# Reordering the start of a perceiver kernel: keys first, queries in a pipeline, context sums last

**Profile.** The page is one execution under the profiler, slowest core; times in us unless marked ns, Lnnn a source line. Parts: engine busy times, 40 slices in busy tenths (PEclk is TensorE's granted clock), DMA queues, the critical chain, the costliest instruction groups (busy, mean ns, idle before and its releaser), DMA issues.

```text
span 735.0 us, 10181 instructions
## 1 busy us (share of the span) xinstructions
PE 683.1 (93%) x3474; PEld 515.3 (70%) x3474; DVE 539.7 (73%) x827; ACT 298.1 (41%) x559; POOL 334.6 (46%) x211
## 2 busy tenths in 40 slices
PE   7969899999999999999999989899888878999997
PEld 4565856758667586765865668778645657999997
DVE  3899879797897969979799743466566746666664
ACT  1633324507154270634605041165134543555552
POOL 0483393857939487593854011142100202544540
PEclk9989999999999999999999999899999999999999
DMA  9500000000000000000423260600700011354400
GB/s 320 208 0 2 1 14 2 1 0 15 1 0 0 0 14 0 0 0 0 155 78 126 92 294 1 285 1 0 283 18 0 1 40 42 135 175 150 148 21 14
DMA packets 12078, 48.49 MB, mean 66 GB/s; under 512 B 1808, under 2 KB 2064, under 8 KB 10768
## 3 DMA queue, kind: packets, MB, share of 16 engines
q1 hardware_dynamic: 10896, 46.34, 17.0%
q10 hardware_dynamic: 1152, 1.77, 0.7%
HBM read 47.84 MB, written 0.26 MB: 65 GB/s over the span
## 4 chain that ended last, share of the span: by engine, by line
PE 72%; DVE 16%; issue 4%; ACT 4%; POOL 2%; DMA 1%; DVEq 0%; SPq 0%; ACTq 0%; POOLq 0%
PE ps L1286 13%; PE ps L1265 8%; PE ps L1247 6%; PE ps L1463 6%; PE ps L1465 5%; PE ps L1464 5%; PE ps L1278 4%; PE ps L1279 4%; PE ps L1280 3%; PE ps L1401 2%; PE ps L1232 2%; PE ps L1446 2%; PE ps L1367 2%; PE ps L1269 2%; ACT P L674 2%
## 5 line engine op out<-in xcount | busy, mean ns | idle before, releaser
L406 POOL TENSOR_TENSOR psums<-psums,S 128x512 f32<-128x512 f32 x104 | 148.9, 1432 | 9.1
L1286 PE MATMUL ps<-S,V 128*128 128x512 f32 x256 | 128.9, 595 | 1.4 <-ACT S L528 1.4
L834 DVE SCALAR_TENSOR_TENSOR S<-ps,krstd,maskT 128x512 f32<-128x512 f32 x128 | 93.5, 741 | 28.5 <-POOL krstd L385 28.2
L824 DVE TENSOR_TENSOR M<-M,S 128x512 f32<-128x512 f32 x112 | 104.6, 934 | 0.4
L1278 PE MATMUL ps<-QH,KH 128*128 (+1 forms) x128 | 97.0, 758 | 2.0 <-DVE S L834 2.0
L1265 PE MATMUL ps<-wkv,ctxT 128*128 128x128 f32 x512 | 85.9, 296 | 0.2 <-ACT K L510 0.2
L414 POOL TENSOR_TENSOR KL<-K,KH 128x512 fp32r<-128x512 f32 x32 | 49.0, 1534 | 80.1 <-ACT K L510 80.1
L860 DVE TENSOR_TENSOR S<-S,ps 128x512 f32<-128x512 f32 x128 | 77.3, 682 | 11.0 <-PE ps L1299 11.0
L465 POOL TENSOR_TENSOR guL<-gu,guH 128x1408 fp32r<-128x1408 f32 x16 | 51.4, 3214 | 66.7 <-ACT guH L650 66.7
L528 ACT ACTIVATE S<-S 128x512 f32<-128x512 f32 x128 | 71.4, 622 | 7.4 <-DVE S L860 7.4
L1265 PEld LDWEIGHTS ps<-wkv,ctxT 128*128 128x128 f32 x512 | 68.3, 194 | 1.5 <-ACT K L510 1.0
(11 more groups left out here) (242 smaller groups left out, 1405.4 us busy)
## 6 DMA issues: line engine op xcount, KB each, us to landing
gu<-in_gu SPq DMA_DIRECT2D x16, 704.0 KB, 4.3
w<-in_w SPq DMA_DIRECT2D x1, 4608.0 KB, 13.6
dn<-in_down SPq DMA_DIRECT2D x12, 384.0 KB, 3.2
ctxT<-in_ctxT SPq DMA_DIRECT2D x8, 512.0 KB, 13.3
wo<-in_wo SPq DMA_DIRECT2D x2, 2048.0 KB, 10.8
d<-in_d SPq DMA_DIRECT2D x1, 2304.0 KB, 19.5
wq<-in_wq SPq DMA_DIRECT2D x4, 512.0 KB, 10.7
wsw<-in_wsw SPq DMA_DIRECT2D x1, 2048.0 KB, 7.6
```

The lines of the kernel that those rows point to most:

```text
L406: nc.gpsimd.tensor_tensor(psums[b][:], S[:, 0, :] if j == 1 else psums[b][:], S[:, j, :], ALU.add).then_inc(psum_step, 1)
L824: nc.vector.tensor_tensor(M[:], S[:, 0, :] if j == 1 else M[:], S[:, j, :], ALU.max).then_inc(max_step, 1)
L834: nc.vector.scalar_tensor_tensor(out=S[:, j, :].rearrange("p (h q) -> p h q", h=GH), in0=SC[j % 3][:].rearrange("p (h q) -> p h q", h=GH), ...
L1286: last = mm(PO[:], V[b][:, j, :], S[:, j, :], start=(j == 0), stop=(j == NT - 1))
```

**Old kernel.**

- time, median of 3 executions: 737.43 us (737.23 to 738.99)
- span of the profiled execution, first to last instruction: 735.0 us
- mean granted TensorE clock: 0.979
- busy: PE, DVE, POOL, ACT: 683.1 us (93%), 539.7 (73%), 334.6 (46%), 298.1 (41%)
- chain that ended last, by engine: PE 72%, DVE 16%, issue 4%, ACT 4%, POOL 2%, DMA 1%

**Task.**

```python
q = (hidden_states @ Wq + bq).reshape(b, s, NH, HD).transpose(0, 2, 1, 3)
k = (encoder_hidden_states @ Wk + bk).reshape(b, se, NKV, HD).transpose(0, 2, 1, 3)
v = (encoder_hidden_states @ Wv + bv).reshape(b, se, NKV, HD).transpose(0, 2, 1, 3)
q = _rmsnorm(q, qn_w)
k = _rmsnorm(k, kn_w)
scores = jnp.einsum('bhsd,bhed->bhse', q, k) * scale + attention_mask
out = jnp.einsum('bhse,bhed->bhsd', softmax(scores), v)
```

**Modification.** The first loads are those of the keys: context of batch 0 ahead of the query weights, key weights ahead of the query bias. The matrix engine makes the first group's keys, then works unit by unit: project unit u, turn unit u - 3 (`QLAG`), with value chunks in the last rounds. Every unit has its own variance, inverse root (128x4 on GpSimd) and scaling, all scalings on GpSimd. Turned queries use two banks of PSUM instead of seven. The decay scan moves ahead of the queries on VectorE, the context sums behind the last low part and ahead of the key variances. Core of the diff:

```diff
-            for c in range(NKV):
-                sp.dma_start(wq[:, :, c * GW:(c + 1) * GW], a["wq"][:, :, c * GW:(c + 1) * GW]).then_inc(in_wq[c], 16)
             for c in range(NC):
                 sp.dma_start(ctxT[:, 0, :, c * GW:(c + 1) * GW],
                              a["ctxT"][:, 0, :, c * GW:(c + 1) * GW]).then_inc(in_ctx[0][c], 16)
+            for c in range(NKV):
+                sp.dma_start(wq[:, :, c * GW:(c + 1) * GW], a["wq"][:, :, c * GW:(c + 1) * GW]).then_inc(in_wq[c], 16)
...
-            pool.wait_ge(q_var, 1)
-            rsqrt(rstd[:], var[:], B * NH).then_inc(q_rstd, 1)
-            pool.wait_ge(q_rstd, 1)
-            nc.gpsimd.tensor_tensor(q_tok[:, 1], q_tok[:, 1], rstd[:, NH:2 * NH].unsqueeze(2).broadcast_to([P, NH, P]),
-                                    ALU.mult).then_inc(q_scaled[1], 1)
+
+            def query_scale(u):
+
+                heads = slice(u // B * GH, (u // B + 1) * GH)
+                pool.wait_ge(q_var, u + 1)
+                rsqrt(qrstd[:, u % B, heads], qvar[:, u % B, heads], GH).then_inc(q_rstd, 1)
+                pool.wait_ge(q_rstd, u + 1)
+                nc.gpsimd.tensor_tensor(q_tok[:, u % B, heads, :], q_tok[:, u % B, heads, :],
+                                        qrstd[:, u % B, heads].unsqueeze(2).broadcast_to([P, GH, P]),
+                                        ALU.mult).then_inc(q_scaled, 1)
...
             key_lows(0, 0)
+            for u in range(B * NKV):
+                query_scale(u)
             key_norms(0, 0)
...
+            act.wait_ge(qkn_ready, 1)
+            for u in range(B * NKV + QLAG):
+                if u < B * NKV:
+                    query_squares(u)
+                else:
+                    value_chunk(0, 0, u - B * NKV)
+                if u >= QLAG:
+                    query_high(u - QLAG)
+            for t in range(QLAG, NC):
+                value_chunk(0, 0, t)
...
             dve.wait_ge(in_bq, 16)
-            for u in range(B * NKV + 1):
+            dve.wait_ge(qkn_ready, 1)
+            for u in range(B * NKV + QLAG + 1):
                 if u < B * NKV:
...
+                    query_bias(u)
+                if 1 <= u <= B * NKV:
+                    query_vars(u - 1)
+                if u >= QLAG + 1:
+                    query_low(u - QLAG - 1)
+
...
             dve.wait_ge(cdec_ready, 1)
-            context_sum(0)
-            dve.wait_ge(q_rstd, 1)
-            nc.vector.tensor_tensor(q_tok[:, 0], q_tok[:, 0], rstd[:, 0:NH].unsqueeze(2).broadcast_to([P, NH, P]),
-                                    ALU.mult).then_inc(q_scaled[0], 1)
-            context_sum(1)
-            dve.wait_ge(csum_ready, B * KD)
+            for b in range(B):
+                context_sum(b)
...
-            for u in range(B * NKV):
-
-                dve.wait_ge(qT_ready, u + 1)
-                nc.vector.scalar_tensor_tensor(out=QL[:, u // NKV, u % NKV, :], in0=QR[u][:], scalar=qkn[:, 0:1],
-                                               in1=QH[:, u // NKV, u % NKV, :].bitcast(F32),
-                                               op0=ALU.mult, op1=ALU.subtract).then_inc(ql_ready, 1)
-                if u == 4:
-                    key_vars(0, 0)
+            key_vars(0, 0)
             dve.wait_ge(in_mask, 16)
             dve.wait_ge(cdec_summed, 1)
             half(-1, 1, -1, pv=False)
...
+            def turn_queries(u):
+                pe.wait_ge(q_scaled, u + 1)
+                if u >= 2:
+                    pe.wait_ge(ql_ready, u - 1)
+                for h in range(GH):
+                    last = tr(QR[u % 2][:, h * P:(h + 1) * P], q_tok[:, u % B, u // B * GH + h, :], ident)
+                last.then_inc(qT_done, 1)
...
-            value_chunks(0, 0, first=True, between={2: lambda: turn_queries(range(5))})
-            turn_queries(range(5, B * NKV))
-            pe.wait_ge(ql_ready, 5)
+            for u in range(B * NKV + QLAG):
+                if u < B * NKV:
+                    project_queries(u)
+                else:
+                    value_chunks(0, 0, [u - B * NKV])
+                if u >= QLAG:
+                    turn_queries(u - QLAG)
+            value_chunks(0, 0, range(QLAG, NC))
             half(-1, 1, -1, pv=False)
```

More of the change, by code:

```diff
@@ L54 @@
 SW = (0, 1, 3, 4)
+QLAG = 3
 def rope_at(u):
@@ L239, in perceiver @@
         qss = sb("qss", B, NH)
+        qvar = sb("qvar", B, NH)
+        qrstd = sb("qrstd", B, NH)
         mq = sb("mq", GH)
@@ L256, in perceiver @@
         PR = ps[3:5]
-        QR = [ps[i] for i in (6, 7, 0, 1, 2, 3, 4, 6)]
+        QR = [ps[6], ps[7]]
         MISC, MB, PO = ps[5], ps[6], ps[7]
@@ L270, in perceiver @@
         q_done, q_biased, q_squared, q_summed = (sem(n) for n in ("q_done", "q_biased", "q_squared", "q_summed"))
-        q_var, q_rstd, q_scaled = sem("q_var"), sem("q_rstd"), [sem("q_scaled0"), sem("q_scaled1")]
+        q_var, q_rstd, q_scaled, qkn_ready = (sem(n) for n in ("q_var", "q_rstd", "q_scaled", "qkn_ready"))
         qT_done, qT_ready = sem("qT_done"), sem("qT_ready")
@@ L481, in _ @@
             act.dma_start(cols[:], a["cols"]).then_inc(in_cols, 16)
+            act.dma_start(wkv[:], a["wkv"][:, 0, :]).then_inc(in_wkv, 16)
             act.dma_start(bq[:], a["bq"].broadcast_to([P, NH * P])).then_inc(in_bq, 16)
-            act.dma_start(wkv[:], a["wkv"][:, 0, :]).then_inc(in_wkv, 16)
+            act.wait_ge(in_cols, 16)
+            act.wait_ge(consts_set, 1)
+            nc.scalar.activation(onesR[:], ones[:], ACT.Copy).then_inc(onesR_set, 1)
+            nc.scalar.activation(sig[:, 0:1], cols[:, 4:5], ACT.Exp, scale=-1.0).then_inc(exp_dec, 1)
             act.dma_start(bv[:], a["bv"]).then_inc(in_bv, 16)
@@ L488, in _, with query_squares @@
             act.dma_start(bias1[:], a["bias1"].broadcast_to([P, E1])).then_inc(in_rows, 16)
[L489 to L492, removed]
-            for u in range(B * NKV):
+            def query_squares(u):
                 act.wait_ge(q_biased, u + 1)
@@ L499, in _, with query_high @@
                                      ACT.Square).then_inc(q_squared, 1)
+            def query_high(u):
+                act.wait_ge(qT_done, u + 1)
+                nc.scalar.activation(QH[:, u % B, u // B, :], QR[u % 2][:], ACT.Identity,
+                                     scale=qkn[:, 0:1]).then_inc(qT_ready, 1)
             bk = wkv[:, KD * 2 * P:KD * 2 * P + 1]
@@ L770, in _ @@
             nc.vector.tensor_copy(xnT[:].rearrange("p k n -> p (k n)"), SC[0][:]).then_inc(xT_ready, 1)
+            dve.wait_ge(exp_dec, 1)
+            c = dve_step(nc.vector.tensor_scalar(sig[:, 1:2], sig[:, 0:1], 1.0, None, ALU.add))
+            d = dve_step(nc.vector.tensor_tensor(qkn[:], cols[:, 0:1], cols[:, 1:2], ALU.mult))
+            dve.wait_ge(dve_step.sem, c)
+            c = dve_step(nc.vector.reciprocal(sig[:, 2:3], sig[:, 1:2]))
+            dve.wait_ge(dve_step.sem, d)
+            nc.vector.tensor_scalar(qkn[:], qkn[:], SCALE, None, ALU.mult).then_inc(qkn_ready, 1)
@@ new lines, in _, with heads, query_bias @@
+            dve.wait_ge(dve_step.sem, c)
+            nc.vector.tensor_tensor_scan(cdec[:, ::-1], sig[:, 2:3].broadcast_to([P, SE]),
+                                         ones[:, 0:1].broadcast_to([P, SE]), 0.0, ALU.mult, ALU.add).then_inc(cdec_ready, 1)
+            def heads(u):
+                return slice(u // B * GH, (u // B + 1) * GH)
+            def query_bias(u):
+                dve.wait_ge(q_done, u + 1)
+                nc.vector.tensor_tensor(q_tok[:, u % B, heads(u), :].rearrange("p h d -> p (h d)"),
+                                        SC[1 + u % 2][:], bq[:, u // B * GW:(u // B + 1) * GW],
+                                        ALU.add).then_inc(q_biased, 1)
@@ new lines, in query_vars, with query_low @@
+            def query_vars(u):
+                dve.wait_ge(q_squared, u + 1)
+                nc.vector.reduce_sum(qss[:, u % B, heads(u)],
+                                     qsq[:, u % 2, :].rearrange("p (h d) -> p h d", h=GH), AX.X).then_inc(q_summed, 1)
+                dve.wait_ge(q_summed, u + 1)
+                nc.vector.tensor_scalar(qvar[:, u % B, heads(u)], qss[:, u % B, heads(u)], 1.0 / P, 1e-6,
+                                        ALU.mult, ALU.add).then_inc(q_var, 1)
+            def query_low(u):
+                dve.wait_ge(qT_ready, u + 1)
+                nc.vector.scalar_tensor_tensor(out=QL[:, u % B, u // B, :], in0=QR[u % 2][:], scalar=qkn[:, 0:1],
+                                               in1=QH[:, u % B, u // B, :].bitcast(F32),
+                                               op0=ALU.mult, op1=ALU.subtract).then_inc(ql_ready, 1)
@@ L784, in _ @@
-            dve.wait_ge(q_summed, B * NKV)
-            nc.vector.tensor_scalar(var[:], qss[:].rearrange("p b h -> p (b h)"), 1.0 / P, 1e-6,
-                                    ALU.mult, ALU.add).then_inc(q_var, 1)
+                    query_bias(u)
[3 more added lines that the diff above has]
```

(20 more changed lines are left out.)

**Outcome.** New time over old: 1.008, so slower.

The changed kernel takes 743.24 us (median of 4 executions, 741.84 to 745.57) against 737.33 us before (4 executions): 5.9 us more, a ratio of 1.008 with a 95% interval of 1.0058 to 1.0103. Its profiled execution took 741.97 us, with a span of 740.2 us against 735.0.

A forecast was written before the change was run, and what follows sets the result against it. Matrix engine and VectorE alternate as limit of the first 57 us. Low parts at 48.5, sums 9.2, key norm 2.90 and hand-overs 0.3 put the first tile near 60.9, 3.9 us later: 741.5 us predicted, range 738.0 to 745.5.

The forecast's parts named there:

- the 5.2 us hole ahead of the turned queries: Matrix engine's wait for scaled queries in the first 57 us: claimed to go, with no matrix work removed.
- The term for the sums: Four context sums on VectorE, between low query parts and key variance: 2.29 us each, 9.2 us together.
- The start of the chain: Keys start at 10.1 us; VectorE finishes the low query parts about 48 us, 48.5 with half a microsecond for waits.
- The hand-overs: Between the context sums and the first score tile: 0.3 us, beside 2.90 us for the key norm on GpSimd.
- The low clock: After the matrix engine idles over 9 us before the scores: may cost up to 1 us, partly hidden by VectorE's pace.
- Nothing later gives time back: After the first score tile: no later step recovers any of its 3.9 us delay.
- The rival: At the kernel's start: keys near 8 us, sums 2.0 us each, first tile 57.6 us, kernel 738 us; no change given 0.17.

**Why the prediction was right about the direction and short of the size.**

**The main cause** is the place of the four context sums on VectorE: behind the last low query part, ahead of the key variance that every score tile needs. From 48.70 to 58.05 us VectorE works on nothing else, the key norm on GpSimd (2.90 us) follows in the open, and the matrix engine, done at about 52 us, waits 10.6 us for the first tile. With the sums left out the kernel took 733.01 us, 10.2 less than the changed kernel's 743.24. With two of the four moved into VectorE's idle time ahead of the queries it took 738.28. With this placement put into the old order, which moves the key variance behind the sums too, that kernel rose from 737.08 to 744.91 us. No run put the key variance ahead of the sums, so how the loss divides between the sums and the exposed norm is read from the timeline alone.

**What the pipeline of query units saves is less than what the sums cost.** The forecast was that the 5.2 us hole ahead of the turned queries closes; it did. With the sums late in both orders, the new order had its first score tile 2.0 us sooner (61.83 against 63.87 us); in time it was 1.7 us faster in the medians (743.24 against 744.91), within the spread of its executions. The old order without any sums was not run.

**The term for the sums was right.** Forecast 9.2 us from one quiet sum of 2.29 us; measured 9.35 us. That is their length, not what they cost: with the sums left out the key variance had to wait for the matrix engine's key sums until 50.49 us, and the first tile came 8.0 us sooner (53.85 against 61.83). In the old order the four had lasted 2.29 to 5.57 us each, beside GpSimd's work, and the low parts waited behind them; in the new one they run quietly at 2.28 to 2.29 each, but in the open. The Trainium skill, "SBUF — State Buffer", section "Who interferes with whom", says that a VectorE instruction with two inputs in SBUF contends with a GpSimd instruction that reads SBUF. The trace agrees: with two sums moved early, beside GpSimd's subtractions of the key parts, the second took 3.23 us, and the four subtractions 8.98 us together, where each took 1.27 us in the changed kernel.

**The start of the chain was nearly right.** Forecast: low parts done at 48.5 us; measured 48.7. The keys started at 10.96 us, not 10.1, as their first context chunk landed later than the query weights had. From there to the end of the low parts it took 37.7 us, not 38.4, so two errors partly cancelled and the close hit is in part luck.

**The hand-overs were mis-sized.** The forecast put 2.90 us for the key norm and 0.3 us for all hand-overs; the norm took 2.90 us, but from the start of the key variance at 58.05 us to the first tile at 61.83 are 3.78 us, so 0.9 us goes to the variance (0.17 us) and to hand-overs. With the sums left out, and in the old order with late sums, the same stretch took 3.36 and 3.35 us; the runs don't show why. The first tile came at 61.83 us, not 60.9: 4.8 us later than before in place of 3.9.

**The low clock was mis-sized.** "Up to 1 us" was forecast. In the changed kernel the granted clock is 0.50, the lower of the two levels, from 56 us until about 66 us, and the products of the fourth tile and a key chunk run at it: the fifth tile starts 5.89 us behind the first, against 4.22 us before (57.01 to 61.23). That is 1.7 us, and a lag of 6.5 us at that tile. With constant matmuls filling the wait almost to its end the clock stayed at 1.00 and the fifth tile came 4.22 us behind the first. The Trainium skill, "TensorE: Matmul & The Clock Gate", section "Part 1: The HAM clock gate", has the clock at 1.2 GHz after idleness and 2.4 GHz after activity; the two levels in the rows here, 0.50 and 1.00, agree with that ratio.

**"Nothing later gives time back" did not hold in the profiled executions.** Before, the matrix engine's clock fell at the first group's maxima: spreading them took 2.08 us at a granted clock of 0.53 (81 to 84 us). In the changed kernel that step found the clock at 1.00 and took 1.16 us. So the lag of 6.5 us at the reduction of the maxima (80.44 against 86.97 us) becomes 5.6 us at the first subtraction (83.30 against 88.91). At the end of the span it is 5.2 us (740.2 against 735.0), in the medians 5.9. Whether the change caused this is not shown. Spreading the maxima took 2.08 us also with two sums moved early and in the old order with late sums, where the clock had been low at the first tiles too, and 1.16 us with the sums left out, where it had not; each kernel has one profiled execution.

The predicted 741.5 us is 1.7 us low. It held 3.9 us for the first tile and, in effect, 0.2 us for the clock. The runs show 0.9 us more at the first tile, 1.5 us more of clock and about 0.9 us given back: 1.5 of the 1.7 us. What is left isn't resolved: the four executions of the changed kernel alone spread over 3.7 us, in step with the mean granted clock (0.982 at 741.84 and 741.97 us, 0.977 at 744.51, 0.975 at 745.57).

The rival, that the keys start near 8 us and the sums take 2.0 us each, so that nothing changes, failed in both of its conditions: 10.96 us and 2.29 us.

**What to carry to other kernels.**

When work is moved off one wait, ask what it now stands ahead of on its own engine. Here 9.35 us of sums that no later score step needs moved from in front of the low query parts to in front of the key variance, and what the pipeline gained (2.0 us at the first tile, with the sums late in both orders) was lost to a wait of 10.6 us; the same engine had 9.5 us of idle time ahead of the queries, and putting half of the sums there recovered 5.0 us. And the end of a long wait isn't its whole price: see whether the clock of the matrix engine has fallen when the work returns, and whether a later stage that ran at the low clock before now runs at the high one. Here that later fall came and went between kernels without a cause that the runs show, so a forecast cannot count on it.

**What the runs showed of the hardware that was not expected.**

Filling most of the wait was of no use for the clock. With 38 constant matmuls in the wait of 10.6 us a pause of 2.12 us remained, the granted clock fell to 0.50 just after work had returned (0.92 on average from 62 to 63 us, 0.50 from 63 on), and the fifth tile came 5.87 us behind the first. With the sums left out, a pause of 2.0 us passed at a clock of 1.00. So near-equal pauses ended differently, and the runs don't show why.

With 46 matmuls the clock was 1.00 from 62 to 66 us, but 0.72 on average from 84 to 90 us, and spreading the maxima took 1.78 us in place of 1.16. That keeping the clock up in one place moves the fall to another is not shown: with two sums moved early the clock was low in both places, and with the sums left out in neither. The waits just ahead of the spreading were alike whether the clock fell or not (0.78 us in the kernel before and in the changed one).

Executions of one kernel differ in their mean granted clock, and the time goes with it: with the sums left out the ten went from 729.33 us at 0.991 to 740.51 us at 0.972, which is more than the change itself is worth.
